# Row products of a filter network as three rounded passes, and issued later

## The edit

Each row product becomes three fp32r passes (high x high, high x low, low x high, by `product`). ScalarE copies `coef` to a rounded high part, VectorE subtracts that from `coef` for the low part; `row_taps` is split once. `coef` has three buffers in place of two. The row product of row m-2 now stands behind the coefficient product of row m; row 6 closes the step, and row 7 is done behind layer 2 of the next step. The chunks of x and the group-norm pieces move one layer later (n = 3 to 7). Step 0 is written out in front of the loop.

```diff
-        coef = [T.sb(f"coef{i}", [TAPS, WIDE]) for i in range(2)]
+        HELD = 3
+        coef = [T.sb(f"coef{i}", [TAPS, WIDE]) for i in range(HELD)]
+        coef_parts = [[T.sb(f"coef{i}_{part}", [TAPS, WIDE], F32R) for part in ("high", "low")] for i in range(HELD)]
+        taps_parts = [T.sb(f"row_taps_{part}", [TAPS, ROWS], F32R) for part in ("high", "low")]
...
-            with eng.Fori(0, X_LOOP) as s:
+            step(0, True)
+            with eng.Fori(1, X_LOOP) as s:
...
# TensorE
-                    if 2 <= n < 2 + chunks_of(s):
-                        turn_chunk(s, n - 2)
+                    if 3 <= n < 3 + chunks_of(s):
+                        turn_chunk(s, n - 3)
...
                 def row_pass(s, m):
-                    pe.wait_ge(coef_done, s * TAIL + m + 1)
+                    pe.wait_ge(coef_low, s * TAIL + (m + 1))
...
-                    nc.tensor.matmul(row_ps[m % 2][:ROWS, :], row_taps[:], coef[m % 2][:],
-                                     start=True, stop=True).then_inc(row_mm, 1)
+                    product(nc, row_ps[m % 2][:ROWS, :], [part[:] for part in taps_parts],
+                            [part[:] for part in coef_parts[m % TAIL % HELD]], start=True, stop=True).then_inc(row_mm, 1)
...
                     for n in range(2, PER):
                         deeper_layer(s, n)
+                        if n == 2 and has_before(s):
+                            row_pass(s, -1)
                         between_layers(s, n)
...
-                        if m:
-                            row_pass(s, m - 1)
+                        if m >= 2:
+                            row_pass(s, m - 2)
                         if more and m == RPE_ROWS + 1:
                             first_layer(s + 1, 0)
                         if more and m == TAIL - 1:
                             mean(s + 1, 0)
-                    row_pass(s, TAIL - 1)
+                    row_pass(s, TAIL - 2)
+                    if not more:
+                        row_pass(s, TAIL - 1)
# ScalarE
                     for m in range(TAIL):
-                        act.wait_ge(row_mm, s * TAIL + m + 1)
...
+                        act.wait_ge(coef_done, s * TAIL + m + 1)
+                        act.wait_ge(row_mm, s * TAIL + max(m + 1 - HELD, 0))
+                        nc.scalar.activation(coef_parts[m % HELD][0][:], coef[m % HELD][:], ACT.Copy).then_inc(coef_high, 1)
+                        if m >= 2:
+                            take_row(s, m - 2)
                         if more and m == RPE_ROWS:
                             squares(s + 1, 0)
                         if more and m == RPE_ROWS + 1:
                             rectify(0)
-                        if more and m == TAIL - 2:
+                        if more and m == TAIL - 1:
                             roots(s + 1, 0)
+                    take_row(s, TAIL - 2)
# VectorE
-                    if 2 <= n < 2 + chunks_of(s):
-                        measure_chunk(s, n - 2)
+                    if 3 <= n < 3 + chunks_of(s):
+                        measure_chunk(s, n - 3)
...
+                def low_coef(s, m):
+                    dve.wait_ge(coef_high, s * TAIL + m + 1)
+                    dve.wait_ge(row_mm, s * TAIL + max(m + 1 - HELD, 0))
+                    nc.vector.tensor_tensor(coef_parts[m % HELD][1][:], coef[m % HELD][:], coef_parts[m % HELD][0][:].bitcast(F32),
+                                            ALU.subtract).then_inc(coef_low, 1)
...
+                        if m:
+                            low_coef(s, m - 1)
...
                     if more:
                         low_parts(s + 1, 0)
                         next_scale(s + 1, 0)
+                    low_coef(s, TAIL - 1)
```

More of the change, by code:

```diff
@@ L209, in kernel_rows_phase @@
             "inputs_in", "weights_in", "tail_in", "turned", "measured", "seen", "chain", "group_mm", "gn_rooted", "gn_mm", "gn_ready"))
+        coef_high, coef_low = T.sem("coef_high"), T.sem("coef_low")
         coords_in = [T.sem(f"coords_in{u}") for u in range(2)]
@@ L236, in measured_by, with has_before @@
             return s * PER_STEP if not isinstance(s, int) else min(s * PER_STEP, X_CHUNKS)
+        def has_before(s):
+            return not isinstance(s, int) or s > 0
         def over_steps(eng, step):
-            with eng.Fori(0, X_LOOP) as s:
+            step(0, True)
+            with eng.Fori(1, X_LOOP) as s:
                 step(s, True)
@@ L336, in spread_rows @@
                         pe.wait_ge(gn_ready, b - 1)
-                        pe.wait_ge(row_out, (X_LOOP + 2) * TAIL)
+                        pe.wait_ge(row_out, (X_LOOP + 2) * TAIL - (b == 2))
                     for i, col in enumerate((gn_scale, gn_shift)):
@@ L345, in between_layers @@
                 def between_layers(s, n):
-                    if 2 <= n < 2 + chunks_of(s):
-                        turn_chunk(s, n - 2)
+                    if 3 <= n < 3 + chunks_of(s):
+                        turn_chunk(s, n - 3)
                     if isinstance(s, int) and s == X_LOOP + 1:
[L350 to L353, removed]
+                        if n in (3, 4):
+                            group_means(n - 3)
+                        if n == 7:
+                            spread_rows(0)
+                            spread_rows(1)
                     if isinstance(s, int) and s == X_LOOP + 2 and n >= 2:
@@ L392, in row_pass @@
                 def row_pass(s, m):
-                    pe.wait_ge(coef_done, s * TAIL + m + 1)
-                    if m < 2:
+                    pe.wait_ge(coef_low, s * TAIL + (m + 1))
+                    if 0 <= m < 2:
                         if chunks_of(s):
@@ L399, in row_pass @@
                             pe.wait_ge(gn_ready, 2 if s == X_LOOP + 1 else BATCH)
-                    pe.wait_ge(row_out, s * TAIL + max(m - 1, 0))
-                    nc.tensor.matmul(row_ps[m % 2][:ROWS, :], row_taps[:], coef[m % 2][:],
-                                     start=True, stop=True).then_inc(row_mm, 1)
+                    pe.wait_ge(row_out, s * TAIL + (max(m - 1, 0) if m >= 0 else m - 1))
+                    product(nc, row_ps[m % 2][:ROWS, :], [part[:] for part in taps_parts],
+                            [part[:] for part in coef_parts[m % TAIL % HELD]], start=True, stop=True).then_inc(row_mm, 1)
                 def step(s, more):
@@ L409, in step @@
                         deeper_layer(s, n)
+                        if n == 2 and has_before(s):
+                            row_pass(s, -1)
                         between_layers(s, n)
                     pe.wait_ge(tail_in, 16 * len(tail_loads))
-                    pe.wait_ge(low_consts, 4)
+                    pe.wait_ge(low_consts, 5)
                     for m in range(TAIL):
@@ L466, in roots, with take_row @@
                     nc.scalar.activation(root[n % 2][:], ms_ps[n % 2][:, :TAPS_PAD], ACT.Sqrt).then_inc(rooted, 1)
+                def take_row(s, m):
+                    u, r = divmod(m % TAIL, RPE_ROWS)
+                    act.wait_ge(row_mm, s * TAIL + (m + 1))
+                    if r == 0:
+                        act.wait_ge(stored[u], s * 16)
+                    nc.scalar.activation(rows_out[u][:, r, :], row_ps[m % 2][:ROWS, :], ACT.Copy).then_inc(row_out, 1)
                 def step(s, more):
@@ L471, in step @@
                         rectify(n)
+                        if n == 2 and has_before(s):
+                            take_row(s, -1)
                         roots(s, n)
-                        if isinstance(s, int) and s == X_LOOP + 1 and n == 4:
+                        if isinstance(s, int) and s == X_LOOP + 1 and n == 5:
                             act.wait_ge(chain, VAR)
@@ L476, in step @@
                     for m in range(TAIL):
-                        u, r = divmod(m, RPE_ROWS)
-                        act.wait_ge(row_mm, s * TAIL + m + 1)
-                        if r == 0:
-                            act.wait_ge(stored[u], s * 16)
-                        nc.scalar.activation(rows_out[u][:, r, :], row_ps[m % 2][:ROWS, :], ACT.Copy).then_inc(row_out, 1)
+                        act.wait_ge(coef_done, s * TAIL + m + 1)
[3 more added lines that the diff above has]
+                            take_row(s, m - 2)
                         if more and m == RPE_ROWS:
@@ L485, in step @@
                             rectify(0)
-                        if more and m == TAIL - 2:
+                        if more and m == TAIL - 1:
                             roots(s + 1, 0)
+                    take_row(s, TAIL - 2)
+                    if not more:
+                        take_row(s, TAIL - 1)
                 squares(0, 0)
@@ L493, in _ @@
                 nc.scalar.activation(w_out[0][:], raw_out[:], ACT.Copy).then_inc(high_consts, 1)
+                nc.scalar.activation(taps_parts[0][:], row_taps[:], ACT.Copy).then_inc(high_consts, 1)
                 over_steps(act, step)
@@ L590, in between_layers @@
```

(18 more changed lines are left out.)

## The program it belongs to

```python
def rpe_coeffs(rpe_in_w, rpe_in_b, rpe_h_w, rpe_h_b, rpe_out_w, rpe_out_b):
    t = jnp.asarray(_COORDS) @ rpe_in_w.T + rpe_in_b
    for i in range(RPE_LAYERS):                      # 3
        t = jax.nn.relu(simple_rms(t)) @ rpe_h_w[i].T + rpe_h_b[i]
    g = jax.nn.relu(simple_rms(t)) @ rpe_out_w.T + rpe_out_b
...
af = jnp.fft.rfft2(a, axes=(1, 2))
```

## Baseline

| what | us |
|---|---|
| median of three runs (lowest, highest) | 5421.32 (5418.6, 5423.04) |
| profiled execution, its own time | 5428.35 |
| its span | 5426.6 |
| TensorE busy over the span | 5245.8 (97%) |
| first 620 us: TensorE busy | 604.11 |
| first 620 us: VectorE busy | 379.57 |
| first 620 us: ScalarE busy | 280.34 |
| granted TensorE clock in that stretch | 1.00 of full speed |
| first row's eviction start, last row's eviction start | 49.6, 670.6 |
| eight transposes of one chunk of x on TensorE (at 257.51) | 0.93 |

### Its profile

The page is one execution under the profiler, slowest core; times in us unless marked ns, Lnnn a source line. Parts: engine busy times, 40 slices in busy tenths (PEclk is TensorE's granted clock), DMA queues, the critical chain, the costliest instruction groups (busy, mean ns, idle before and its releaser), DMA issues. The chain is left out here.

```text
span 5426.6 us, 88825 instructions
## 1 busy us (share of the span) xinstructions
PE 5245.8 (97%) x26936; PEld 3653.4 (67%) x26936; DVE 3927.7 (72%) x6063; ACT 2458.1 (45%) x4678; POOL 2491.1 (46%) x1381
## 2 busy tenths in 40 slices
PE   9999999997999999999998999999989999988999
PEld 6777655554555555555556777777667777765999
DVE  6666566666999999999995666666635666665887
ACT  4444478784344334333334555555532222211555
POOL 0000044443999999999995554555301111111332
PEclk9999999998999999999999999999999999998999
DMA  3222167775444444444446666666533333423443
GB/s 109 88 88 71 42 195 218 220 220 167 150 151 148 150 151 148 150 151 148 149 134 181 198 203 195 196 203 196 163 106 99 103 113 107 120 82 93 122 123 113
DMA packets 349116, 782.55 MB, mean 144 GB/s; under 512 B 43433, under 2 KB 147845, under 8 KB 339460
## 3 DMA queue, kind: packets, MB, share of 16 engines
q1 hardware_dynamic: 326596, 703.91, 43.9%
q10 hardware_dynamic: 22400, 77.08, 4.0%
HBM read 420.49 MB, written 360.38 MB: 144 GB/s over the span
## 5 line engine op out<-in xcount | busy, mean ns | idle before, releaser
L890 POOL TENSOR_TENSOR co_prod<-co_cross 111x512 f32<-111x512 f32 x448 | 849.8, 1897 | 0.0
L824 ACT ACTIVATE co_y_out<-co_y_ps 112x512 f32<-112x512 f32 x448 | 268.0, 598 | 927.3 <-PE co_y_ps L770 922.6
L887 POOL TENSOR_TENSOR co_prod<-co_direct 111x512 f32<-111x512 f32 x448 | 577.0, 1288 | 203.1 <-PE co_y_ps L770 115.1
L864 DVE TENSOR_TENSOR co_direct<-co_v_ps,co_spec 111x1024 f32<-111x1024 f32 x448 | 543.7, 1214 | 91.8 <-PE co_v_ps L135 87.5
L1974 POOL TENSOR_TENSOR at_t<-at_t,at_p_bias 112x1024 f32<-112x1024 f32 x56 | 137.7, 2472 | 900.1 <-DMA at_t<-t_tiles 900.1
L866 DVE TENSOR_TENSOR co_cross<-co_v_ps,co_spec 111x1024 f32<-111x1024 f32 x448 | 541.9, 1210 | 0.0
L135 PE MATMUL co_v_ps<-co_v_high,co_col_fwd_high 112*111 112x512 f32 x896 | 506.1, 565 | 1.5 <-DVE co_cross L866 1.4
L768 PE MATMUL co_y_ps<-co_prod,co_col_inv 111*112 111x512 f32 x896 | 458.2, 592 | 0.0
L770 PE MATMUL co_y_ps<-co_prod,co_col_inv 111*112 111x512 f32 x896 | 457.5, 592 | 0.1
L844 DVE TENSOR_TENSOR co_v_low<-co_v_in,co_v_high 112x1024 fp32r<-112x1024 f32 x224 | 372.5, 1663 | 0.0
L135 PE MATMUL co_v_ps<-co_v_low,co_col_fwd_high 112*111 112x512 f32 x896 | 354.3, 395 | 0.0
(11 more groups left out here) (269 smaller groups left out, 14135.3 us busy)
## 6 DMA issues: line engine op xcount, KB each, us to landing
v_rows<-pr_rows_out SPq DMA_DIRECT2D x56, 1792.0 KB, 8.2
co_v_in<-v_rows SPq DMA_DIRECT2D x448, 224.0 KB
y_rows<-co_y_out SPq DMA_DIRECT2D x448, 224.0 KB
mx_y_in<-y_rows SPq DMA_DIRECT2D x224, 448.0 KB, 5.4
kr_x_in<-x SPq DMA_DIRECT2D x56, 448.0 KB, 3.7
kern_rows<-kr_rows_out SPq DMA_DIRECT2D x28, 896.0 KB, 4.7
pr_x_in<-x SPq DMA_DIRECT2D x112, 224.0 KB
mx_x_in<-x SPq DMA_DIRECT2D x56, 448.0 KB, 5.3
```

The costliest lines, as they stand in the source:

```text
L824: nc.scalar.activation(y_out[:, b, :], y_ps[b % 2][:2 * SIDE, :], ACT.Copy).then_inc(y_ready, 1)
L864: nc.vector.tensor_tensor(direct[b % 2][:], v_ps[b % 2][:POINTS, :], spec[i][:, :2 * WIDE], ALU.mult).then_inc(real_terms, 1)
L887: nc.gpsimd.tensor_tensor(prod[b % 2][:, :WIDE], direct[b % 2][:, :WIDE], direct[b % 2][:, WIDE:], ALU.subtract).then_inc(real_ready, 1)
L890: nc.gpsimd.tensor_tensor(prod[b % 2][:, WIDE:], cross[b % 2][:, :WIDE], cross[b % 2][:, WIDE:], ALU.add).then_inc(combined, 1)
```

## On the chip

Change in run time: -0.2%.

| | before | after |
|---|---|---|
| median of 21 runs, us | 5417.88 | 5407.33 |
| ratio after / before (95% interval) | | 0.998 (0.9974 to 0.9987) |
| profiled execution, its span, us | 5426.6 | 5398.1 |
| start of the last row's eviction, us | 670.6 | 660.5 |
| first matmul of the second stage, us | 686.7 | 677.2 |

The kernel is 10.55 us faster by the medians. The stage that the change touches is 9.5 to 10.1 us shorter, which agrees with it within the interval (7 to 14 us).

A forecast was written before the change was run, and what follows sets the result against it. The prediction took TensorE to bound the stage and summed -19 (row products), -7 (old wait), +8 and +5 (new waits) to -13 us, -11 after about 2 us for handoffs and the last step: 5410 us, between 5400 and 5421.

The forecast's parts named there:

- two likely outcomes: Whole kernel: faster by over 0.2%, chance 0.50, or within 0.2% of the time before, chance 0.39.
- That TensorE bounds this stage: First stage: TensorE busy 604 of the first 620 us, so row product cost counts in full unless new waits arise.
- The saving of 0.17 us a row: Row products on TensorE: 0.69 us as three passes against 0.87, on 112 rows, saving 19 us.
- The old wait of 0.49 us: TensorE waiting for `coef` before a step's first row product: gone, saving 7 us over 14 steps.
- VectorE's measurement of the fifth chunk of x: Just before the tail: delays the third coefficient product, losing about 0.75 us in each of 11 steps, 8 us.
- The wait for the seventh row's low part: Step's end: low part made behind the eighth `coef`, costing 0.4 us on each of 13 steps, 5 us.
- The eighth row product behind layer 2: Row product carried into the next step: should wait for nothing.
- The writing-out of step 0: Step 0 in front of the loop: costs nothing that the prediction could see.
- The new work on ScalarE and VectorE fits: Added splitting of `coef`: fits, as both engines are under 65% busy.
- The way to the slower side: In-order queues block each other, both step ends lose 1 us more: 28 us back, about 5438 us; slower 0.11.
- The forecast of -11: Whole kernel: terms sum to -13 us, less about 2 us for handoffs and the last step.
- handoffs and the last step: Allowance at the end of the sum: about 2 us of cost, taking -13 us to -11.

## Review

### Why the prediction was right, and where it was off

The main cause of the 10.55 us (ratio 0.998, 0.9974 to 0.9987) is TensorE's own time for a row product: three rounded passes take 0.70 us in the stream, the float32 product 0.87. With the float32 product put back and all else as changed, the gain was gone (ratio 1.0008, 0.9998 to 1.0018), and the stage's last eviction came 16.0 us later, at 676.5 against 660.5. With the new places alone, float32 and no split, the kernel took as long as before (1.0001, 0.9991 to 1.0011). A loop step saves 1.29 us on its eight row products and 0.49 us on a wait that went; two new waits for VectorE cost 0.78 and 0.29 us, which leaves 0.7. The change of 0.20% (0.13 to 0.26) lies on the line that the prediction drew between its two likely outcomes, so the runs do not tell them apart.

Point by point:

- That TensorE bounds this stage, so that its time counts in full: right. The stage is shorter by what TensorE saves less what it waits.
- The saving of 0.17 us a row, 19 us in all: right in the stream, and 1 us too large in all, since over the eight places of a step it is 1.29 us, 0.16 each, or 18 us. Putting the float32 product back cost 16.0 us, as a longer row product also hides 0.17 us a step of the wait at the step's end (0.64 us from the mean to the row product in place of 0.81).
- The old wait of 0.49 us in front of a step's first row product "goes", 7 us over 14 steps: this is the term that was most mis-sized. The wait was read from one step and multiplied by all of them; the list of waits has it 11 times, in the steps in which five chunks of x are measured, so it was worth 5.4 us.
- VectorE's measurement of the fifth chunk of x, now just ahead of the row products, makes the third coefficient product wait, 0.75 us in 11 steps: right in kind, count and about in size. The wait measured 0.58 us; the first row product, right behind that product, stands off another 0.11, and the first pass after the wait takes 0.32 us where one in the stream takes 0.23: 0.78 in all. (The first pass after the 0.11 is 0.06 longer as well, but so was the row product behind the old wait.) With only 8 of the 448 columns measured the wait fell from 0.58 to 0.09 us and a step from 46.24 to 45.87 us.
- The wait for the seventh row's low part at the end of a step, 0.4 us: right in kind, but it measured 0.29 us (0.81 us from the mean's start to the row product in place of 0.52), and 0.74 us by the list of waits in the last step. With that low part made ahead of the eighth `coef` it vanished in all steps but the last, and a step took 45.94 us.
- The eighth row product behind layer 2 waits for nothing: right. It starts 0.40 us after the matmul in front of it, and what stood there before started after 0.41. The writing-out of step 0 costs nothing: with it alone, the stage was 0.7 us shorter in one execution, of which 0.6 arose where TensorE came up to speed earlier, in the first 25 us.
- The new work on ScalarE and VectorE fits: right (VectorE is now busy for 72% of the first 660 us, ScalarE for 54%), but only by the new places. With the three passes in the old places the kernel took 0.79% more (0.58 to 0.99, two executions), since TensorE then stood 1.87 us in front of each step's first row product, and at the step's end came to the last one 1.20 us after the mean in place of 0.52. The way to the slower side that the prediction named, queues that block each other at the ends of a step, is this one; two products' distance keeps it away.

One loop step adds up: the row products save 1.29 us; the wait at the tail's start went from 0.49 to 0.58, +0.09; the longer first pass behind it and the row product's gap, +0.20; the end, +0.29. That is -0.71 us, and a step went from 46.99 to 46.24, -0.75. Over the stage: -1.5 us up to step 1, by which step 0's eighth row product is not yet done, -7.5 for ten loop steps, -1.5 for steps 11 and 12, +0.5 for the last one, which does a ninth row product, carried over from the step before, and ends with two in a row behind a low part: -10.0, and the last eviction came 10.1 us earlier. The forecast of -11 was close partly by luck, as its errors cancel: it credited 1 us too much for the row products and 1.6 us too much for the old wait, and it charged 1.4 us too much for the low parts (5.2 in place of 3.8 over 13 steps) and about 1 us too much for handoffs and the last step (2, where about 1 us is left: the other terms as measured give -11.1, the stage took -10.1).

### What to carry to other kernels

Where TensorE bounds a stage, a float32 product can be cheaper as three rounded passes (low x low is left out), if the splitting is done on engines with room and the product stands far enough behind its operand: here the chain of three operations (0.75, 0.63 and 0.68 us) fitted into two products' distance, and with one product's a gain of 10 us became a loss of 42, 35 of it in the stage itself. When work is moved away from a wait, look for what now stands in that place in the other engine's queue: 1.15 us of measuring moved ahead of the tail and cost 0.4 us a step. And count a wait in the list of waits before multiplying one sight of it by the number of steps.

### What the runs showed of the hardware

- The float32 product of 512 columns costs 0.87 us in the stream, 3.8 times one fp32r pass of 0.23. The Trainium skill, page "FP8 and Floating Point Precision", section "TensorE Precision Notes", says that true float32 takes four passes through the array. The traces come near it: four passes of this length would be 0.92 us by estimate, 0.05 more than measured.
- Behind a wait of under 2 us the clock can fall. With the passes in their old places TensorE stood 1.87 us in front of the first row product of a step, and in two of ten loop steps the granted clock then fell to half, 1.2 GHz. Busy time and clock by stretch in that kernel (columns: stretch, length, TensorE, weight loads, VectorE, ScalarE and GpSimd busy with their counts, granted clock, DMA share, GB/s), for the same place in three successive steps:

```profile
197.00:200.50 3.50, 3.50 (x17) 2.55 (x15) 1.74 (x3) 2.00 (x4) 0.00 (x0) 1.00 0.00 0
246.50:249.90 3.40, 3.40 (x9) 2.46 (x9) 1.44 (x2) 0.84 (x3) 0.00 (x0) 0.50 0.00 0
296.00:299.50 3.50, 3.50 (x16) 2.65 (x17) 1.73 (x3) 1.69 (x3) 0.00 (x0) 1.00 0.00 0
```

  and the passes of the middle stretch, which start 0.43 us apart in place of 0.23:

```profile
246.61 0.63 PE L135 MATMUL kr_t_ps<-kr_w_out_low,kr_rect_high 128*111 128x512 f32 x1
247.04 0.63 PE L135 MATMUL kr_t_ps<-kr_w_out_high,kr_rect_low 128*111 128x512 f32 x1
```

  Those two steps took 50.3 us and the others 49.17, so each fall cost 1.1 us. The wait was 1.72 us in the list in the step before as well, where the clock stayed. The Trainium skill, page "TensorE: Matmul & The Clock Gate", Part 1, has a monitor set the clock by how busy the engine was lately. Both falls came behind such a wait, which agrees with it, but the same wait passed without a fall in the other steps, and why was not tested. In the kernel after, whose waits are 0.58 us at most inside the loop, the granted clock was 1.00 in every loop step.
